# Recurrence with its two normalisations: side work moved by one step, weight magnitudes found a turn earlier, first roots taken from the ScalarE table

### What is the reference?

```python
def _ln_t(v, eps=1e-05):
    m = jnp.mean(v, axis=-1, keepdims=True)
    s = jnp.var(v, axis=-1, keepdims=True)
    return (v - m) / jnp.sqrt(s + eps)

xt = jnp.swapaxes(x, 0, 1)
xi = xt @ U_i + b_i
xg = xt @ U_c + b_c
xo = xt @ U_o + b_o
def step(carry, xs):
    h, c = carry
    ...
    i_t = jax.nn.sigmoid(xi_t + h @ V_i)
    g_t = jnp.tanh(xg_t + h @ V_c)
    o_t = jax.nn.sigmoid(xo_t + h @ V_o)
    c_new = h * c + i_t * g_t
    h_new = o_t * jnp.tanh(c_new)
    return ((h_new, c_new), h_new)
```

### Which lines change?

It moves pieces to later steps on PE and ACT, moves `sums_in(0)` ahead of `prepare(0, 0, 3)`, renumbers the root steps, gives the first turn's root to the ACT table and a reciprocal, and finds weight maximum 15 in turn 0 and the overall one behind step 0 of turn 15.

```diff
 (PE)
                     if k == 6:
                         prepare(2 * i + 1, 1, 3)
+                    if k == 7:
                         prepare(2 * i + 1, 1, 4)
...
-                    if k == 10 and not last:
+                    if k == 11 and not last:
                         turn_in(i + 1)
-                    if k == 10 and not first:
+                    if k == 11 and not first:
                         turn_out(i - 1)
-                    if k == 12 and not last:
+                    if k == 13 and not last:
                         pe.wait_ge(s["in_ready"], i + 2)
                         prepare(2 * i + 2, 0, 1)
                         prepare(2 * i + 2, 0, 2)
-                    if k == 13 and not last:
+                    if k == 14 and not last:
                         prepare(2 * i + 2, 0, 4)

             centre_in(0)
             prepare(0, 0, 0)
+            sums_in(0)
             prepare(0, 0, 3)
-            sums_in(0)
             turn_in(0)
 (ACT)
-                act.wait_ge(s["root_step"], 11 * (j + 1))
+                act.wait_ge(s["root_step"], 11 * j)
...
-                act.wait_ge(s["root_step"], 11 * (j + 3))
+                act.wait_ge(s["root_step"], 11 * (j + 2))
...
-                    if k == 9 and not last:
+                    if k == 10 and not last:
                         spread_in(i + 1)
-                    if k == 9 and not first:
+                    if k == 10 and not first:
                         spread_out(i - 1)

+            act.activation(root[:, 0, 0:1], p["ident"][:, 0:1], ACT.Sqrt).then_inc(s["warm"], 1)
             square_in(0)
             move_in(0)
+            act.wait_ge(s["in_summed"], 1)
+            act.activation(root[:, 2, IN], sums(0), ACT.Sqrt, bias=m.eps5[:, 0:1]).then_inc(s["deviation"], 1)
             act.activation(tc[:, 0:1], p["ident"][:, 0:1], ACT.Tanh).then_inc(s["warm"], 1)
-            spread_in(0)
 (DVE)
+            def largest(j):
+                dve.tensor_reduce(m.wtop[:, bass.ds(j, 1)], m.w12[:, bass.ds(j * HW, HW)], AXX,
+                                  ALU.max, apply_absolute_value=True).then_inc(s["top_found"], 1)
...
-                    if k == 14:
-                        dve.tensor_reduce(m.wtop[:, bass.ds(i, 1)], m.w12[:, bass.ds(i * HW, HW)], AXX,
-                                          ALU.max, apply_absolute_value=True).then_inc(s["top_found"], 1)
-                if last:
-                    dve.wait_ge(s["top_found"], TURNS)
-                    dve.tensor_reduce(m.etop[:], m.wtop[:], AXX, ALU.max).then_inc(s["top_found"], 1)
+                    if k == 14 and not last:
+                        largest(i)
+                    if k == 15 and first:
+                        largest(TURNS - 1)
+                    if k == 0 and last:
+                        dve.wait_ge(s["top_found"], TURNS)
+                        dve.tensor_reduce(m.etop[:], m.wtop[:], AXX, ALU.max).then_inc(s["top_found"], 1)
...
-            dve.wait_ge(s["in_summed"], 1)
-            for k in range(11):
-                root_step(0, k, IN)
+            dve.wait_ge(s["deviation"], 1)
+            dve.reciprocal(root[:, 1, IN], root[:, 2, IN]).then_inc(s["root_done"], 1)
+            dve.wait_ge(s["root_done"], 1)
+            dve.tensor_copy(wide_root[:, 0, :].rearrange("p (n c) -> p n c", n=4),
+                            root[:, 1, IN].unsqueeze(2).broadcast_to([P, 4, C])).then_inc(s["in_spread"], 1)
             scale_in(0)
```

More of the change, by code:

```diff
@@ L1919, in body @@
                     if 4 <= k < 9:
-                        root_step(i + 1, 2 * (k - 4), of)
-                        root_step(i + 1, 2 * (k - 4) + 1, of)
+                        root_step(i, 2 * (k - 4), of)
+                        root_step(i, 2 * (k - 4) + 1, of)
                     if k == 9:
-                        root_step(i + 1, 10, of)
+                        root_step(i, 10, of)
                     if k == 11 and not last:
@@ L1949, in _ @@
             dve.tensor_copy(moved[:, 1, :], dev(1)).then_inc(s["on_moved"], 1)
-            dve.wait_ge(s["deviation"], 1)
+            dve.wait_ge(s["deviation"], 2)
             dve.reciprocal(root[:, 1, OUT], root[:, 2, OUT]).then_inc(s["root_done"], 1)
-            dve.wait_ge(s["root_done"], 1)
+            dve.wait_ge(s["root_done"], 2)
             dve.tensor_copy(wide_root[:, 1, :].rearrange("p (n c) -> p n c", n=4),
```

### Where does the old version spend its time?

How to read it: one execution, slowest core, us unless ns; L and a number is a source line. 1 busy time by engine, 2 the same in 40 slices (tenths; PEclk the granted TensorE clock), 3 DMA queues, 4 the chain that set the end, 5 groups by cost and what they waited for, 6 DMA issues and landing times. The chain is left out here.

```text
span 1279.2 us, 24547 instructions
## 1 busy us (share of the span) xinstructions
PE 1021.4 (80%) x8065; PEld 585.7 (46%) x8065; DVE 860.2 (67%) x2877; ACT 530.9 (41%) x1404; POOL 248.7 (19%) x327
## 2 busy tenths in 40 slices
PE   6877786667999677777777777756955999999996
PEld 2366652253676555555555555543522333333332
DVE  7786746745566466666666666662366888888885
ACT  3543534353444233334333333333533445454542
POOL 4604003200100000000000000000000555555656
PEclk9988988878899855555555555556986999999998
DMA  7000002000000000000000000000005665555550
GB/s 240 1 2 1 1 2 83 0 1 1 3 1 1 1 2 0 0 0 0 0 0 0 0 0 0 0 1 2 1 1 116 137 137 118 130 121 128 125 123 9
DMA packets 11254, 47.55 MB, mean 37 GB/s; under 512 B 1840, under 2 KB 6320, under 8 KB 6704
## 3 DMA queue, kind: packets, MB, share of 16 engines
q1 hardware_dynamic: 11184, 46.62, 15.2%
HBM read 43.99 MB, written 2.62 MB: 36 GB/s over the span
## 5 line engine op out<-in xcount | busy, mean ns | idle before, releaser
L2365 ACT ACTIVATE ex_gated<-wide,unscale 128x1024 f32<-128x1024 f32 x128 | 142.1, 1113 | 138.9 <-PE wide L2331 138.0
L2381 DVE TENSOR_TENSOR ex_hid<-wide,ex_gated 128x1024 f32<-128x1024 f32 x128 | 156.0, 1223 | 38.2 <-ACT ex_gated L2365 28.1
L2307 POOL TENSOR_TENSOR ex_acc<-ex_part,ex_acc 128x512 f32<-128x512 f32 x120 | 152.4, 1270 | 95.5 <-DVE ex_part L2397 81.8
L1733 PE MATMUL wide<-h,vh 128*128 128x16 f16 x768 | 64.6, 182 | 91.0 <-DVE h L1906 90.3
L1824 ACT ACTIVATE terms<-wide 128x32 f32<-128x32 f32 x256 | 54.2, 212 | 178.9 <-PE wide L1737 176.0
L1733 PEld LDWEIGHTS wide<-h,vh 128*128 128x128 f16 x768 | 46.0, 112 | 161.5 <-DVE h L1906 159.5
L2343 PE MATMUL wide<-ex_hid,w 128*64 128x512 f32 x512 | 116.7, 598 | 0.0
L1897 DVE TENSOR_TENSOR_SCAN cells<-terms 128x48 f32<-128x48 f32 x256 | 66.0, 258 | 71.6 <-ACT terms L1824 64.8
L2005 POOL COPY sg_x<-xpad 128x512 f32 x8 | 4.8, 613 | 558.9 <-SPq L1970 524.0
L2331 PE MATMUL wide<-xh,wh 64*128 64x512 f16 x512 | 98.6, 381 | 5.4 <-PEq L83 3.7
L2331 PE MATMUL wide<-xh,wl 64*128 64x512 f16 x512 | 97.7, 378 | 0.0
(11 more groups left out here) (394 smaller groups left out, 2096.5 us busy)
## 6 DMA issues: line engine op xcount, KB each, us to landing
ex_d<-route SPq DMA_DIRECT2D x64, 512.0 KB, 6.4
par_attn<-in_attn SPq DMA_DIRECT2D x1, 2704.0 KB, 13.5
par_rest<-in_rest SPq DMA_DIRECT2D x1, 2523.5 KB, 18.9
L_xin<-in_x SPq DMA_DIRECT2D x8, 256.0 KB, 6.0
w<-in_w SPq DMA_DIRECT2D x1, 2048.0 KB, 8.3
out<-ex_acc SPq DMA_DIRECT2D x16, 128.0 KB, 3.2
w<-in_w SPq DMA_DIRECT2D x1, 512.0 KB, 9.3
route<-ro_dt SPq DMA_DIRECT2D x2, 256.0 KB, 2.0
```

The source lines that it names most:

```text
L1733: pe.matmul(ig[:, g, :] if g < 2 else o, v[:, g, :], h1[:], start=False, stop=False, skip_group_check=True)
L2307: pool.tensor_tensor(acc[:, t % 2, :], part[:, (e // 2) % 2, e % 2, :], acc[:, t % 2, :] if e else tile_of(m.xa, t), ALU.add)\
L2365: act.activation(gated[:, n % 2, :], pair_of_up(n // GS, 2 * (n % GS))[:], ACT.Silu, scale=m.unscale[:, 0:1]).then_inc(s["gated_ready"], 1)
L2381: dve.tensor_tensor(hid[:, n % (2 * GS), :], pair_of_up(n // GS, 2 * (n % GS) + 1)[:], gated[:, n % 2, :], ALU.mult).then_inc(s["hid_ready ...
```

### How fast was the old version?

| what | value |
|---|---|
| time, median of 3 runs (lowest, highest) | 1278.22 us (1278.16, 1282.11) |
| the profiled execution's own time, and its span | 1281.04 us, 1279.2 us |
| busy share of the span: PE, DVE, ACT, POOL | 80%, 67%, 41%, 19% |
| granted TensorE clock, mean of the span | 0.777 |
| granted clock in the slices of the recurrence | 0.5, before and behind it 0.8 to 0.9 with single slices of 0.6 |
| last instruction of the stage before the recurrence ends, first one of the recurrence starts | 433.89 us, 434.82 us |
| start of the scans of steps 0 to 16 of one turn | 575.17, 576.74, 578.32, 579.90, 581.48, 583.07, 584.64, 586.32, 587.90, 589.48, 591.64, 593.22, 594.80, 596.68, 598.25, 599.84, 601.42 us |

### What was predicted before the run?

The prediction took the recurrence as bound by one chain through PE, ACT and DVE, not throughput; 14 (recurrence) + 2 (first turn) + 8 (tail) = 24 us off 1278.2 gave 1254.2, expected 1254.5 us, range 1250.0 to 1259.0 us.

### Did it help?

New time over old: 0.983, so faster.

| | before | changed |
|---|---|---|
| median of 4 runs (lowest to highest) | 1278.87 us (1278.16 to 1282.11) | 1259.10 us (1257.39 to 1260.64) |
| profiled execution, its own time and span | 1281.04, 1279.2 us | 1260.17, 1258.3 us |
| mean granted TensorE clock | 0.777 | 0.778 |

The ratio of the times is 0.983, with a 95% interval of 0.981 to 0.985. The changed kernel is faster by 1.5 to 1.9%.

The account below looks back on a forecast made before the run.

Parts of the forecast that it names:

- The recurrence, 14 us forecast: 255 steps from first to last scan: 417.5 us, 14.6 over 255 times 1.58; moving side work saves 14 us.
- three long steps per turn: Steps 6 to 7, 9 to 10 and 12 to 13 cost 1.68, 2.16 and 1.88 us; undisturbed 1.58.
- Spreads and preparations fit in the gaps one step on: In the turns: both spreads fit between two tanhs a step later; the preparation pair at step 13 costs nothing.
- The first turn, 2 us forecast: Ahead of the first turn: table and reciprocal cut PE's wait from 2.76 to 0.90 us, saving 1.9; term 2 us.
- The forecast 0.3 us for the earlier sums: Ahead of the first turn: earlier sums return about 0.3 us; the Sqrt table load may take as much.
- The tail, 8 us forecast: Behind the last turn: with the DMA pair a turn earlier, the next stage opens at 868.8, not 876.84: 8 us.
- the hand-over: Behind the last turn: about 0.9 us from the end of the scaling, 867.81, to the next stage's opening at 868.8.
- The sum of 24 us, 1254.5 us forecast: Whole kernel: 14 + 2 + 8 = 24 us off 1278.2 gives 1254.2; 1254.5 us expected.
- nothing on the other side: Whole kernel: no cost offsets the 24 us; the added first-turn reduction fits where the others do.
- The rival by TensorE's clock: Behind the recurrence: clock stays at 0.5 two slices of 32 us longer, losing 32 us, ending at 1286; chance slower 0.01.

### Why the prediction held in its mechanism, and where its number was off

The main cause of the gain: in each turn of the recurrence side work had stood in the way of the chain of steps at three places, and moved one step on it stands in gaps. At two of them, the spreads of the roots on ScalarE and the input preparations on TensorE, it came before its operand was there; at the third, TensorE had two pieces in one step. That is 14.6 of the 24.2 us that the touched stretches lost: the 255 steps take 402.9 us instead of 417.5. With these moves alone the kernel took 1264.4 us beside 1278.7, 14.3 us less. The second cause is the weight maximum found a turn earlier, 7.7 us in the traces; the third the first root from the table, 1.9 us.

Point by point:

- *The recurrence, 14 us forecast: 14.6 in the trace.* The prediction read three long steps per turn (0.58, 0.30 and 0.10 us over 1.58) as the whole excess, and rounded its sum down: 13.7 us in the loop turns and 0.9 in the first and last. With the spreads of the roots put back at step 9 the scans took 8.5 us longer (0.58 in 14 turns and 0.28 in the first and last are 8.7), by ScalarE waiting 0.80 us for the last root step with the next gates behind it. With the input preparations put back at step 12 they took 4.3 us longer (0.30 in 14 turns and less in the first are 4.3). In the kernel before, TensorE stood at that step as it did there:

```profile
594.98 1.22 PE L1680 MATMUL wide<-xn_steps,u 128*128 x4 [0.43 <-DVE xn_steps L1881]
595.99 0.27 PE L1733 MATMUL wide<-h,vh 128*128 128x16 f16 x3
```

The rest, 1.7 us, goes to the pair at step 6 that was split. Splitting it was not run by itself, so this share is what is left over and not shown. TensorE waited for nothing there in the kernel before; the second piece ran into the products of the next step, the last of which started 1.19 us after the scan of step 6 (584.64) and not 1.07:

```profile
584.32 0.79 PE L1683 MATMUL wide<-par_rest,ls_bias 3*128 3x128 f32 x2
585.04 0.80 PE L1686 MATMUL wide<-xn_steps,u 128*128 x2
...
585.83 0.23 PE L1737 MATMUL wide<-h,vh 128*128 128x16 f16 x3
```

- *Spreads and preparations fit in the gaps one step on.* They do, the spreads by 0.20 us.
- *The first turn, 2 us forecast: 1.9.* The root from ScalarE's table and a reciprocal gave what was said: from the sums to the transposes 0.97 us instead of 2.76. The forecast 0.3 us for the earlier sums came to 0.1: the Sqrt table load starts 0.5 us behind TensorE's first matmul of the stage and lasts 1.28 us, so the squares start 2.80 us into the stage and not 2.05, and the earlier place of the sums only makes up for that. The Trainium skill (ScalarE: Activation LUTs, What ACT_TABLE_LOAD costs) gives about 1283 ns for a load, and this trace has 1283 ns. It gives about 2.66 us for the whole switch, with a drain; here the next activation starts 1.29 us after the start of the load (439.53, 440.82), so the measured number is the one to use.
- *The tail, 8 us forecast: 7.7.* The stage now ends with the last scaling; in the kernel before, it ended with the two small DMAs. The mis-sized term is the hand-over: 0.9 us was taken from the boundary ahead of the recurrence, and the GpSimd copy that marks the start behind it comes 1.28 us after the scaling ends (852.45, 853.73). With the maximum put back late, that stretch grew by 7.3 us. With that DMA pair at the end it was 14.25, 14.55 and 15.03 us in three traces, so some 0.8 us of this term is the pair's own variation.
- *The sum of 24 us, 1254.5 us forecast: 1259.1 us measured, 0.1 us beyond the upper end of the range.* The sum holds for the touched stretches (24.2 us), but the median fell by only 19.8. The step that failed is "nothing on the other side", which took the untouched stages for constant: they took 839.5 us in this profile and 836.3 before. They are not constant for one and the same kernel either: a second set of runs of the changed kernel gave 1253.4 us, 25.3 below the kernel before beside it, with 832.6 us in the untouched stages. The two sets do not overlap (1257.39 to 1260.64 and 1250.38 to 1256.27 us), so a single slow execution is not the reason, and what set them apart stays open. The stated range was 9 us wide and two sets of one kernel lie 5.7 us apart, so on which side of its end a median falls is in part luck. Over both sets, nine times, the median is 1256.3 us.
- *The rival by TensorE's clock.* The prediction's way to a slower time was that the clock stays at its lower level for two slices of 64 us in all behind the recurrence, a loss of 32 us. That did not come. A small form of it did: some 3 us at 1.2 GHz in the layer normalisation, 1.6 us of time, in two of eight profiles, and the same in the layer normalisation ahead of the recurrence, 1.4 us, in four of them (the kernel before among them), though the code up to there is the same in all eight. The Trainium skill (TensorE: Matmul & The Clock Gate, Part 1: The HAM clock gate) says that the activity window is free-running and that the same kernel therefore starts at the slow clock for a varying stretch. The traces agree in that this stage lasted 18.1 or 19.7 us in one kernel, by whether the clock fell; what decides it in a given execution they do not show. TensorE had been idle for 2.24 us ahead of this stage in both traces of that kernel. The rest of the spread ahead of the recurrence, 430.8 to 435.0 us, was not taken apart.

Left open: with the first root by VectorE's small steps the loop turns lost another 0.07 us each between steps 12 and 13 (the first of them 0.30), where one VectorE instruction began about 0.1 us late; the scans took 1.4 us longer in all. So the pieces fit one step on in that kernel but for this; in the kernel with the moves alone, which has the same small steps, it did not.

### What carries over to other kernels?

In a recurrence whose steps form one chain, measure the distance of the same instruction from step to step and look at the steps that are longer than the rest: what stands there on an in-order engine and waits is in the wrong place, even if its work would fit. Put side work one slot behind the arrival of its operand, not at the slot in which it arrives, put no two pieces where the gap holds one, and issue a DMA round trip whose result only the next stage needs well ahead of the end (here 13 us of round trip, and 22 us of time). When single changes are worth less than the spread of whole runs (here 6 us between two sets of one kernel), compare the stretches between fixed instructions in the traces: over five traces with the same code in them the stretch ahead of the first turn repeated to 0.01 us and the one behind the last to 0.02. The scans repeated to 0.5 in four traces with the same code in the loop turns, and a fifth took 1.4 us more than the changed kernel's first, so a trace of each kernel is not the last word on 1 us.

### What did the runs show of the hardware that was not expected?

- Two dependent small DMAs, a column of 128 values to DRAM and its return as a row on all partitions, took 13.5 us from the first issue (863.12) to the next stage's first instruction (876.62) in the kernel before, and 13.0 in the kernel with the maximum put back late (845.66 to 858.67), and 12.7 in the one with the moves alone (847.09 to 859.80). In the first two and the changed kernel the second was issued 7.0 to 7.7 us after the first. Of the kernel before:

```profile
863.12 0.32 SPq L1960 DMA_DIRECT2D vrow<-etop  x1
...
870.28 0.32 SPq L1962 DMA_DIRECT2D vall<-vrow  x1
876.62 1.28 ACT L2060 ACT_TABLE_LOAD   x1 [10.54 <-PEq L83]
```

- From the last instruction of the recurrence to the first of the stage behind it took 1.05 us on ScalarE and 1.28 on GpSimd.
- In each of the five traces with the first root from the table, the step from 8 to 9 of the first turn takes 1.82 or 1.83 us instead of 1.58, and in no other turn; in the two that have the moves but the small steps, it is one step of the second turn (1.88 and 1.72 us). In the changed kernel the 0.25 us stand ahead of one VectorE instruction, the one that makes h: it begins 0.47 us and not 0.22 behind the end of the one before it. Why is not known.
